# A bank of their own for the first units' correlations, an early residual load, and another spread of the weight-staging jobs

### Which function is being tuned?

```python
# attention: Q = layernorm(x), K = V = ctx
corr = ifft(fft(q) * conj(fft(k))).real
w, idx = top_k(corr over delays, 9);  w = softmax(w)
out = sum_i w[i] * v[min(idx[i] + pos, L - 1)]
x = x + out
# experts, on layernorm(x)
scores = xf @ Wr.T                        # 64 experts, 16 chosen
G = softmax of the 16 best scores, scattered to 64
h = einsum('nd,krd->nkr', xf, A)
x = x + 2.0 * einsum('nkr,kdr->nd', h * G[:, :, None], B)
```

### Which lines change?

Four things are changed, all at the start. For units 0 to 3 the correlation and the exponentials go to bank 1 (`P_FIRST`) in place of the banks of the transforms `KE` and `Q`, so that `KE` and `Q` of the next unit wait only for the copies that read these banks. The residual of row 0 is loaded at the start and no longer in row 1. The constants' first third is loaded first, and TensorE's first transforms wait for that third only. The staging jobs are spread anew: 25 in place of 27 ahead of unit 4, three in place of two at each of the two places of unit 4.

```diff
-        P_EXP = P_Q
+        P_FIRST = bank[1]
+        FIRST_UNITS = 4
...
-        JOBS_AT = (3, 4, 4, 4, 3, 4, 3, 2, 0, 2, 2, 2, 0)
+        JOBS_AT = (2, 4, 3, 3, 3, 3, 4, 3, 0, 3, 3, 2, 0)
         EARLY = sum(JOBS_AT[:9])
...
+        def first(u):
+            return isinstance(u, int) and u < FIRST_UNITS
+        def corr_bank(u):
+            return P_FIRST if first(u) else P_CORR
+        def exp_bank(u):
+            return P_FIRST if first(u) else P_Q
...
-            for n, dst in enumerate(const_stage):
-                sp.dma_start(dst, split_c[:, n * CH:(n + 1) * CH]).then_inc(split_in[n], 16)
+            load_split(0)
+            sp.dma_start(sign[:, :], sign_c).then_inc(const_in, 16)
             sp.dma_start(plain[:, :, :], plain_c.rearrange("p (n l) -> p n l", l=L)).then_inc(const_in, 16)
-            sp.dma_start(sign[:, :], sign_c).then_inc(const_in, 16)
             load_c(0, 1)
+            load_split(1)
+            load_split(2)
             for n in range(len(stage)):
                 stage_in(n)
+            sp.dma_start(res[:, 0, :], row_of(x, 0)).then_inc(res_in[0], 16)
...
-                    if s == 0 and back:
+                    if s == 0 and back and not (isinstance(m, int) and i == 1):
                         after(sp, result, 2 * i - 4)
                         sp.dma_start(res[:, 1 - k, :], row_of(x, last_row)).then_inc(res_in[1 - k], 16)
...
-            pe.wait_ge(split_ready, len(const_stage))
+            pe.wait_ge(split_ready, 1)
             def start_unit(u):
-                after(pe, marked8, u)
-                after(pe, w_exp, u)
+                if isinstance(u, int) and u <= FIRST_UNITS:
+                    after(pe, ke_r_out, u)
+                    after(pe, ke_i_out, u)
+                else:
+                    after(pe, marked8, u)
+                    after(pe, w_exp, u)
                 three(P_KE[:, :], const("even_fwd_v"), pair(c_op), True, True).then_inc(ke_mm, 1)
...
-                after(pe, top_step, 5 * u - 1)
+                if isinstance(u, int) and u <= FIRST_UNITS:
+                    after(pe, q_swapped, u)
+                    after(pe, zc, u)
+                else:
+                    after(pe, top_step, 5 * u - 1)
                 three(P_Q[:, :], const("even_fwd"), pair(q_op), True, True).then_inc(q_mm, 1)
...
             def correlate(u):
+                if first(u):
+                    after(pe, top_step, 5 * u - 1)
                 for t in range(NT):
-                    last = nc.tensor.matmul(P_CORR[:, t * L:(t + 1) * L], zf[:, t * L:(t + 1) * L], corr_inv,
+                    last = nc.tensor.matmul(corr_bank(u)[:, t * L:(t + 1) * L], zf[:, t * L:(t + 1) * L], corr_inv,
                                             start=True, stop=True)
                 last.then_inc(corr_mm, 1)
+                if isinstance(u, int) and u == 0:
+                    pe.wait_ge(split_ready, len(const_stage))
                 three(P_KO[:, :], const("odd_fwd_v"), pair(c_op), True, True).then_inc(ko_mm, 1)
```

More of the change, by code:

```diff
@@ L310, in _, with load_split @@
             load_c(0, 0)
-            for n, dst in enumerate(const_stage):
-                sp.dma_start(dst, split_c[:, n * CH:(n + 1) * CH]).then_inc(split_in[n], 16)
+            def load_split(n):
+                sp.dma_start(const_stage[n], split_c[:, n * CH:(n + 1) * CH]).then_inc(split_in[n], 16)
+            load_split(0)
+            sp.dma_start(sign[:, :], sign_c).then_inc(const_in, 16)
             sp.dma_start(plain[:, :, :], plain_c.rearrange("p (n l) -> p n l", l=L)).then_inc(const_in, 16)
-            sp.dma_start(sign[:, :], sign_c).then_inc(const_in, 16)
             load_c(0, 1)
+            load_split(1)
+            load_split(2)
             for n in range(len(stage)):
                 stage_in(n)
+            sp.dma_start(res[:, 0, :], row_of(x, 0)).then_inc(res_in[0], 16)
             stage_in_after(range(JOBS_AT[0]))
@@ L593, in body @@
                         for t in range(NT):
-                            last = nc.scalar.activation(P_EXP[:, t * L:(t + 1) * L], P_CORR[:, t * L:(t + 1) * L],
+                            last = nc.scalar.activation(exp_bank(u)[:, t * L:(t + 1) * L], corr_bank(u)[:, t * L:(t + 1) * L],
                                                         ACT.Exp, bias=neg_max[:, t:t + 1])
@@ L701, in statistics, with choose_delays @@
                 nc.vector.bn_aggr(mv[:, n, :], stats[:, n, :, :]).then_inc(done, 1)
-            def choose_delays(u, corr_):
+            def choose_delays(u, corr_, exp_):
                 alone(dve, corr_mm, u + 1)
@@ L723, in choose_delays @@
                 for t in range(NT):
-                    last = stt(w[:, t, :], rest[:, t, :], TAKEN, P_EXP[:, t * L:(t + 1) * L], ALU.is_equal, ALU.mult,
+                    last = stt(w[:, t, :], rest[:, t, :], TAKEN, exp_[:, t * L:(t + 1) * L], ALU.is_equal, ALU.mult,
                                accum_out=w_sum[:, t:t + 1])
@@ L841, in body @@
                     if att:
-                        choose_delays(u, P_CORR)
+                        choose_delays(u, corr_bank(u), exp_bank(u))
                     if ffn and s == 0:
```

### What did one profiled run look like?

How to read it: one execution, slowest core, us unless ns; L and a number is a source line. 1 busy time by engine, 2 the same in 40 slices (tenths; PEclk the granted TensorE clock), 3 DMA queues, 4 the chain that set the end, 5 groups by cost and what they waited for, 6 DMA issues and landing times.

```text
span 1288.2 us, 24300 instructions
## 1 busy us (share of the span) xinstructions
PE 1222.2 (95%) x6464; PEld 1031.1 (80%) x6464; DVE 993.5 (77%) x3396; ACT 987.9 (77%) x1858; POOL 807.1 (63%) x774
## 2 busy tenths in 40 slices
PE   3449999999999999999999999999999999999997
PEld 2337788888888888888888888888888888888886
DVE  6788877888787788878778887877888787787732
ACT  6878788877878887787888788878878887887720
POOL 2656576676667667666766766676676667666620
PEclk9969999999999999999999999999999999999999
DMA  6321221201111111111111111111111111111010
GB/s 210 104 91 58 66 67 42 66 30 59 65 65 65 41 65 33 56 65 65 65 41 65 37 53 65 65 65 41 65 39 51 65 65 65 41 65 48 11 33 33
DMA packets 29438, 77.04 MB, mean 60 GB/s; under 512 B 4320, under 2 KB 4448, under 8 KB 29408
## 3 DMA queue, kind: packets, MB, share of 16 engines
q1 hardware_dynamic: 29408, 76.69, 17.7%
HBM read 59.90 MB, written 16.78 MB: 60 GB/s over the span
## 4 chain that ended last, share of the span: by engine, by line
PE 89%; DVE 4%; ACT 3%; DMA 1%; issue 1%; SPq 0%; POOL 0%; DVEq 0%; ACTq 0%; POOLq 0%
PE bank L352 27%; PE bank L354 26%; PE bank L353 26%; PE bank L362 4%; PE bank L411 4%; PE bank L430 2%; DVE bt_lo L771 1%; DVE aw_lo L771 1%; DMA res<-a_t 1%; DVE rest L711 0%; DMA res<-x 0%; ACT wo_s L496 0%; ACT qs L496 0%; ACT bank L594 0%; ACT bt_hi L496 0%
## 5 line engine op out<-in xcount | busy, mean ns | idle before, releaser
L352 PE MATMUL bank<-aw_hi,t_hi 128*128 128x288 f32 (+1 forms) x768 | 252.5, 329 | 1.1 <-DVE t_lo L802 1.1
L354 PE MATMUL bank<-aw_hi,t_lo 128*128 128x288 f32 (+1 forms) x768 | 252.7, 329 | 0.0
L353 PE MATMUL bank<-aw_lo,t_hi 128*128 128x288 f32 (+1 forms) x768 | 252.4, 329 | 0.0
L661 POOL TENSOR_TENSOR qs<-qs,ke_i 128x512 f32<-128x512 f32 x64 | 82.6, 1291 | 258.8 <-ACT ke_i L561 258.8
L352 PE MATMUL bank<-bt_hi,t_hi 128*128 128x512 f32 x512 | 202.6, 396 | 1.4 <-DVE t_lo L802 1.1
L353 PE MATMUL bank<-bt_lo,t_hi 128*128 128x512 f32 x512 | 202.5, 395 | 0.0
L354 PE MATMUL bank<-bt_hi,t_lo 128*128 128x512 f32 x512 | 202.4, 395 | 0.0
L352 PEld LDWEIGHTS bank<-aw_hi,t_hi 128*128 128x128 f32 x768 | 144.7, 188 | 14.1 <-issue 1.3
L353 PEld LDWEIGHTS bank<-aw_lo,t_hi 128*128 128x128 f32 x768 | 144.8, 188 | 12.9
L354 PEld LDWEIGHTS bank<-aw_hi,t_lo 128*128 128x128 f32 x768 | 144.8, 188 | 11.5
L496 ACT ACTIVATE ke_r<-bank 64x512 f32<-64x512 f32 x128 | 75.6, 590 | 57.5 <-PE bank L354 56.6
(11 more groups left out here) (113 smaller groups left out, 3481.7 us busy)
## 6 DMA issues: line engine op xcount, KB each, us to landing
xa<-x SPq DMA_DIRECT2D x32, 512.0 KB, 3.3
c<-ctx SPq DMA_DIRECT2D x64, 256.0 KB, 3.5
res<-x SPq DMA_DIRECT2D x32, 512.0 KB, 3.8
out<-y SPq DMA_DIRECT2D x32, 512.0 KB, 2.9
y<-b_t SPq DMA_DIRECT2D x10, 256.0 KB, 3.1
res<-a_t SPq DMA_DIRECT2D x6, 256.0 KB, 4.1
y<-a_t SPq DMA_DIRECT2D x5, 256.0 KB, 3.1
act_in<-a_t SPq DMA_DIRECT2D x5, 256.0 KB, 4.2
```

The source lines that it names most:

```text
L352: nc.tensor.matmul(dst, st[0], mv_[0], start=start, stop=False)
L353: nc.tensor.matmul(dst, st[0], mv_[1], start=False, stop=False)
L354: return nc.tensor.matmul(dst, st[1], mv_[0], start=False, stop=stop)
L661: tt(qs[:, :], qs[:, :], ke_i[:, s, :], ALU.mult).then_inc(q_terms, 1)
```

### How long did it take before?

| what | before |
|---|---|
| median of 3 runs | 1289.34 us (1288.55 to 1289.42) |
| profiled execution, own time | 1290.0 us |
| its span | 1288.2 us |
| PE busy | 1222.2 us (95%) |
| DVE busy | 993.5 us (77%) |
| ACT busy | 987.9 us (77%) |
| POOL busy | 807.1 us (63%) |
| PE busy in 20 to 30 us, 60 to 70 us, 80 to 90 us | 6.73, 3.32, 2.33 of 10 us |
| PE busy in 150 to 190 us | 40.00 of 40 us |

### What was predicted before the run?

The prediction took the first 130 us to be bound by the chain through ScalarE and VectorE, with TensorE full after 150 us. 7 us lost minus about 5 us gained made 2 us slower: 1291.3 us, range 1284.0 to 1297.0.

### Faster or slower?

New time over old: 1.0058, so slower.

The changed kernel takes 1296.6 us (median of 4 runs, 1295.79 to 1297.09) against 1289.38 us for the kernel before in the same comparison: the ratio is 1.0058, 95% interval 1.0045 to 1.0071. The medians lie 7.2 us apart; the spans of the two profiled executions, 1294.3 us and 1288.2 us, 6.1 us.

The account below looks back on a forecast made before the run.

Parts of the forecast that it names:

- The sign: Whole kernel: 2 us slower, 7 us lost in unit 4 against about 5 us gained; chance of slower 0.41, faster 0.32.
- Two waits of 3.5 us each in unit 4: At unit 4's two places, the third load waits for the first low part to free its buffer: 7 us lost in all.
- The new bank: Units 0 to 3: KE no longer waits 6.27 us on the exponentials, but ScalarE comes late to its copy: 0 gained.
- The early residual: On VectorE, a wait of 3.17 us goes; the swapped copies end shortly after, so about 2 us gained.
- Two jobs fewer ahead of unit 4: Ahead of unit 4: low parts take 1.4 us each in unit 2, so two jobs fewer gain some 2 us.
- The start: Ahead of unit 0: the third job ends the start at 12.79 us; one job less gains about 1.3 us.
- The other side: In unit 4, first stall hidden behind TensorE's expert matmuls, second half covered: only 2 us lost, 1286.3 us; no separate chance given.

### Why was the prediction right in its sign, and which terms were mis-sized?

The main cause. The kernel got slower, 1296.6 us against 1289.38 us (ratio 1.0058, 1.0045 to 1.0071), because the new spread of the staging jobs puts three jobs at each of the two places of unit 4 (the points of its program at which jobs are done), where only two staging buffers are in use. The third high part waits for a load that can't start before the first low part has freed its buffer; ScalarE stands 7.57 us at the first place and 3.26 us at the second, and unit 4 takes 33.08 us in place of 22.33 us (a unit is counted here from its first copy of KE to that of the next). With the old spread put back and everything else of the change kept, the kernel took 1288.25 us beside 1288.47 us for the kernel before; with the new spread alone put into the kernel before, it took 1297.92 us beside 1288.47 us. So the spread alone makes the loss, and the bank and the early loads do not.

The prediction was 1291.3 us: 7 us lost in unit 4, 5 us gained before. The sign and the reason were right; the size was not. The medians give a loss of 7.2 us where 2 us were forecast, and the time lies only 0.4 us inside the stated range (1284.0 to 1297.0 us). The measured sum, from the starts of the copy of KE in the two traces, is 10.75 us lost and 4.76 us gained. That the gain came out near 5 us is luck: it is 1.90 us at the start, 2.2 us from the spread in units 0 to 3 and some 0.6 us from everything else, where 1.3, 2 and 2 us were forecast.

- **Two waits of 3.5 us each in unit 4.** The second was right: 3.26 us. The first was mis-sized by half: 7.57 us. The step that failed is that the load starts when its buffer comes free. The queue that issues loads works in its program's order, and ahead of this load stood that of the next row of `x`, which waits for GpSimd's last reading of the old row; the row of `x` went out at 104.79 us, the weights at 105.16 us. With the weights put ahead of `x` in that queue they went out at 101.94 us, the wait was 3.41 us, and the kernel took 1291.86 us beside 1288.47 us for the kernel before (ratio 1.0022, 1.0013 to 1.0032). So 4.2 us came with the order in the queue: 3.2 us of later issue, and 1.0 us in which the load, then right behind `x`, took longer to land (3.59 us in place of 2.60 us). The 3.3 to 3.5 us that stay are the trip of a load with only two buffers. The three pieces that the prediction names for this trip, 3.1, 0.5 and 0.6 us, add up to 4.2 us; it counted 3.5 us and gave no reason for the difference.
- **The new bank, counted as 0.** Right. KE of unit 3 began 6.5 us ahead of its copy in place of 3.9 us, but ScalarE reads KE only after it has done its exponentials, four copies of KO and the high parts, in its own order. With the bank alone the kernel took 1288.74 us beside 1288.47 us (ratio 1.0002, 0.9992 to 1.0011). A wait of 6.27 us on TensorE was a wait of an engine that was not the last to arrive.
- **The early residual, counted as 2 us.** Wrong, and this is the second term that was mis-sized. VectorE's wait of 3.17 us did go away, but VectorE then waited for ScalarE at the next things that it needs: 1.25 us for the swapped copies and 1.28 us for the first high part. With the old spread, bank, early residual and constants together, unit 2 takes 22.26 us, with the bank alone 22.23 us: the residual is worth nothing there. With the new spread, unit 2 takes 21.09 us in the full change and 21.88 us without bank, residual and constants: at most 0.8 us.
- **Two jobs fewer ahead of unit 4, counted as 2 us.** Right in size, not in its working. One of the two jobs is the one ahead of unit 0, which the prediction had counted already; units 0 to 3 lose a single job (23 in place of 24). Still, with the new spread alone they took 79.22 us in place of 81.44 us, 2.2 us less. Where it comes from: a low part takes 0.69 us alone but 1.75 us while GpSimd runs its own subtractions beside it, and the first place of a unit lies beside these subtractions (in unit 4 the first two low parts take 2.91 us at the first place and 1.28 us at the second). Unit 1, with three jobs in place of four at its first place, took 20.84 us in place of 22.59 us; unit 0, with one job less at its second place, 16.15 us in place of 16.65 us; unit 3, with one job more at its first place, 20.35 us in place of 19.74 us. So one job was worth anything from 0.5 to 1.75 us, and not 1 us each; which place a job stands at counted for more than the number of jobs. The Trainium skill, "SBUF — State Buffer", section "Who interferes with whom", says that a VectorE instruction with two inputs in SBUF contends with a GpSimd instruction that reads SBUF; the low part has two such inputs, and the trace agrees, 0.69 against 1.75 us.
- **The start, counted as 1.3 us for one job less.** The job is worth 0.65 us, its one high part, as the run with the new spread alone shows at its first copy of KE (12.67 us against 13.32 us). In the full change that copy starts 1.90 us earlier; how much of the other 1.25 us is the new order of the constants stays open, since the landing of the first weights also moved by 0.7 us between executions whose loads at the start were the same.
- **The other side.** The prediction's strongest rival had the two stalls half hidden behind TensorE's expert matmuls. Nothing was hidden: the waits sum to 10.83 us, and unit 4 grew by 10.75 us. TensorE ran out of work in that stretch, 3.47 us busy in 108 to 118 us where it had been 9.07 us, and after the idle time its granted clock was 0.50 from 114 to 120 us. That cost nothing further: the two waits alone make up the growth of unit 4, and unit 5, in which the mean granted clock was 0.92 (1.00 before), took 20.81 us after and 20.82 us before.

What stays open: how much of the 4.8 us gained ahead of unit 4 would be left if the third jobs of unit 4 went elsewhere, where they cost time too; that kernel wasn't run.

### What carries over to other kernels?

Count buffers, not only jobs: with two staging buffers the third job at one place can't be prefetched, and it costs a full trip of a load (here 3.3 to 3.5 us) on every engine that works in a fixed order behind it. Then read the issuing queue as an engine of its own: what stands ahead of a load there, and what that waits for, doubled the cost here (7.57 us against 3.41 us). And a wait that is taken from an engine pays only as far as its next input is ready: 3.17 us removed gave 0 to 0.8 us here.

### What did the runs show of the hardware that had not been expected?

- After TensorE had stood idle in unit 4 (0.00 us busy in 112 to 114 us) its granted clock was 0.50, the lower of its two levels, from 114 to 120 us, and it was 0.50 again in 128 to 130 us, after 0.08 us of work in 124 to 126 us; in the kernel before it was 1.00 from 108 to 128 us. Yet unit 5, with a mean granted clock of 0.92 in place of 1.00, was no longer, 20.81 us against 20.82 us: the chain of waits in it runs through ScalarE and VectorE in both kernels, and no matmul stands on it.
- ScalarE's wait for the first weights differed by 1 us between executions of kernels whose loads at the start are the same and in the same order (3.01 us in the kernel before, 1.98 us with the bank alone); the first high part started 0.7 us apart. A difference of a few tenths of a us at the start of one trace is not yet an effect of the change.
